# The output projection taken from PSUM by one VectorE addition instead of a ScalarE copy and a GpSimd addition

## The diff under test

The ScalarE copy from PSUM to `x2T` and the GpSimd addition of `x` in place go. One VectorE instruction reads the bank and `x` and writes `x2T`, and releases the bank. `z_tok w` waits for that release instead of a semaphore of GpSimd. VectorE's plan gets the eight pieces `x2 w`; nothing else in the plans is moved, and `PLAN` stays as it is.

```diff
         VECTOR_PLAN = """
-            conv_k 0, conv_v 0, norm 0, conv_q 0, scale 0, heads 0, conv_k 1, conv_v 1, lower 0, strict 0, first 0,
-            conv_q 1, second 0, lower 1, weigh 0, keep 0, conv_k 2, first 1, conv_v 2, sums 0, second 1, lower 2,
-            keep 1, weigh 1, normal 0, conv_q 2, first 2, sums 1, second 2, conv_k 3, normal 1, keep 2, lower 3,
-            weigh 2, weigh 3, first 3, sums 2, conv_v 3, normal 2, second 3, lower 4, conv_q 3, keep 3, sums 3,
-            first 4, second 4, normal 3, conv_k 4, spikes 0, lower 5, weigh 4, conv_v 4, keep 4, first 5, sums 4,
-            spikes 1, weigh 5, normal 4, second 5, lower 6, keep 5, sums 5, lower 7, conv_q 4, first 6, normal 5,
-            spikes 2, second 6, weigh 6, keep 6, spikes 3, sums 6, first 7, normal 6, second 7, weigh 7, sums 7,
-            spikes 4, normal 7, spikes 5, spikes 6, spikes 7"""
+            conv_k 0, conv_v 0, norm 0, conv_q 0, scale 0, heads 0, conv_k 1, conv_v 1, lower 0, strict 0, first
+            0, conv_q 1, second 0, lower 1, weigh 0, keep 0, conv_k 2, first 1, conv_v 2, sums 0, second 1,
+            lower 2, keep 1, weigh 1, normal 0, conv_q 2, first 2, sums 1, second 2, x2 0, conv_k 3, normal 1,
+            keep 2, lower 3, weigh 2, weigh 3, first 3, sums 2, conv_v 3, normal 2, x2 1, second 3, lower 4,
+            conv_q 3, keep 3, sums 3, first 4, second 4, normal 3, x2 2, conv_k 4, spikes 0, lower 5, weigh 4,
+            conv_v 4, keep 4, first 5, x2 3, sums 4, spikes 1, weigh 5, normal 4, second 5, lower 6, keep 5,
+            sums 5, lower 7, x2 4, conv_q 4, first 6, normal 5, spikes 2, second 6, weigh 6, x2 5, keep 6,
+            spikes 3, sums 6, first 7, normal 6, second 7, weigh 7, x2 6, sums 7, spikes 4, normal 7, x2 7,
+            spikes 5, spikes 6, spikes 7"""
         GPSIMD_PLAN = """
             head 1, norm 1, scale 1, output 0, head 2, strict 1, norm 2, head 3, root 0, strict 2, scale 2, root 1,
-            x2 0, mask 0, strict 3, x2 1, root 2, norm 3, strict 4, head 4, scale 3, x2 2, root 3, strict 5, norm 4,
-            x2 3, root 4, scale 4, strict 6, root 5, x2 4, strict 7, x2 5, root 6, x2 6, root 7, x2 7"""
+            mask 0, strict 3, root 2, norm 3, strict 4, head 4, scale 3, root 3, strict 5, norm 4,
+            root 4, scale 4, strict 6, root 5, strict 7, root 6, root 7"""
...
-            def add_residual(w):
-
-                evicted(pool, ("x2", w))
-                c = chunk_of(w)
-                at = w * WIN - CHUNKS[c][0]
-                pool.tensor_tensor(window(x2T, w), window(x2T, w), x_chunk(c)[:, :, :, at:at + WIN], ALU.add
-                                   ).then_inc(x2_ready, 1)
...
+            def add_residual(w):
+
+                wait_full(dve, ("x2", w))
+                c = chunk_of(w)
+                at = w * WIN - CHUNKS[c][0]
+                dve.tensor_tensor(window(x2T, w),
+                                  ring_bank(("x2", w))[:, 0:C].rearrange("p (a b t) -> p a b t", a=CB, b=B),
+                                  x_chunk(c)[:, :, :, at:at + WIN], ALU.add).then_inc(ring_free[AT["x2", w] % 2], 1)
...
-            def after_attention(w):
-                src = full(("x2", w))
-                freed(("x2", w), act.activation(window(x2T, w), src[:, 0:C].rearrange("p (a b t) -> p a b t", a=CB, b=B),
-                                                ACT.Copy))
...
             def z_tokens(g):
 
                 dst = take(("z_tok", g))
-                pe.wait_ge(x2_ready, g + 1)
+                evicted(pe, ("x2", g))
```

More of the change, by code:

```diff
@@ L191, in build @@
             "otok_ready"))
-        (x2_ready, lower_ready, sum_ready, root_ready, cond_ready) = map(sem, (
-            "x2_ready", "lower_ready", "sum_ready", "root_ready", "cond_ready"))
+        (lower_ready, sum_ready, root_ready, cond_ready) = map(sem, (
+            "lower_ready", "sum_ready", "root_ready", "cond_ready"))
         (wo_ready, pick_ready, map_ready, hid_ready, out_ready) = map(sem, (
@@ L440, in _ @@
             STEPS = {"head": next_head, "output": scale_output, "strict": strict_lower, "norm": key_norm, "scale": scale_keys,
-                     "root": root, "mask": mask_map_rows, "x2": add_residual}
+                     "root": root, "mask": mask_map_rows}
             for kind, n in pieces(GPSIMD_PLAN):
@@ L673, in _ @@
                      "first": lambda w: substitute(w, 0), "second": lambda w: substitute(w, 1), "weigh": weigh_scores,
-                     "keep": keep_state, "sums": sum_squares, "normal": normalise, "spikes": spikes}
+                     "keep": keep_state, "sums": sum_squares, "normal": normalise, "x2": add_residual, "spikes": spikes}
             for kind, n in pieces(VECTOR_PLAN):
@@ L891, in _ @@
                      "bs": spread_beta, "rs": spread_root, "heads": head_keys, "k_tok": tokens_of_keys, "gram": gram_tokens,
-                     "queries": head_queries, "answer_own": answer_squares, "oT": answer_channels, "x2": after_attention,
+                     "queries": head_queries, "answer_own": answer_squares, "oT": answer_channels,
                      "map": map_rows, "z_tok": z_tokens, "z": z_channels, "fc0": lambda g: hidden(g, 0), "fc1": lambda g: hidden(g, 1),
```

## The program it belongs to

```python
h = x @ W_base.T + b_base + lora(x, cond_8)
q, k, v = (silu(short_conv(h @ W.T, taps)) for W, taps in ...)
q, k = l2norm(q), l2norm(k)
for t in tokens:                                   # the delta rule, per head
    v_new = (v[t] - k[t] @ S) * beta[t]
    S = S + outer(k[t], v_new)
    o[t] = (q[t] / 4) @ S
o = o * rsqrt(mean(o * o) + eps) * o_norm_w
x2 = x + o @ Wo.T                                  # what the change touches
z = x2 @ (masked map mixed by cond_8).T + bias
y = square(relu(z @ W_fc.T)) @ W_proj.T
out = x2 + spikes(y) / 5                           # five steps with a threshold
```

## The kernel as it stood

| | before |
|---|---|
| time, median of 3 runs | 288.76 us (288.17 to 291.04) |
| span of the profiled execution, slowest core | 287.0 us (all cores 281.5 to 287.0) |
| TensorE busy | 232.7 us (81%) |
| VectorE busy | 209.8 us (73%) |
| ScalarE busy | 148.1 us (52%) |
| GpSimd busy | 124.6 us (43%) |
| chain that ended last | TensorE 38%, VectorE 30%, ScalarE 11%, GpSimd 10%, issue 7% |

### Its profile

How to read it: one execution, slowest core, us unless ns; L and a number is a source line. 1 busy time by engine, 2 the same in 40 slices (tenths; PEclk the granted TensorE clock), 3 DMA queues, 4 the chain that set the end, 5 groups by cost and what they waited for, 6 DMA issues and landing times.

```text
span 287.0 us, 8338 instructions; the slowest of 8 cores (281.5 to 287.0 us)
## 1 busy us (share of the span) xinstructions
PE 232.7 (81%) x3384; PEld 190.5 (66%) x3384; DVE 209.8 (73%) x511; ACT 148.1 (52%) x361; POOL 124.6 (43%) x267
## 2 busy tenths in 40 slices
PE   0596759739869799598599999899997959997882
PEld 0485548526648496377488997687795838886772
DVE  0025449995996999928697999896899989934423
ACT  0345693564955757817284388499331526415240
POOL 0000007444178789361779811586589504015100
PEclk9996886977968999879779999999999986999999
DMA  6996000000000000000000000000000000000000
GB/s 111 358 307 232 2 2 0 2 0 2 3 2 3 0 6 0 0 2 2 5 1 2 3 2 19 5 2 22 2 2 0 21 0 22 3 2 21 18 21 18
DMA packets 3926, 8.81 MB, mean 31 GB/s; under 512 B 688, under 2 KB 2352, under 8 KB 3504
## 3 DMA queue, kind: packets, MB, share of 16 engines
q1 hardware_dynamic: 3888, 8.28, 9.4%
HBM read 7.23 MB, written 1.05 MB: 29 GB/s over the span
## 4 chain that ended last, share of the span: by engine, by line
PE 38%; DVE 30%; ACT 11%; POOL 10%; issue 7%; DMA 2%; SPq 1%; DVEq 0%; ACTq 0%; POOLq 0%
DVE prod L577 9%; DVE acc L469 7%; PE banks L1165 6%; PE banks L1176 6%; DVE u_lane L583 5%; PE banks L1087 5%; ACT k_heads L789 3%; PE banks L946 2%; ACT q_heads L800 2%; PE banks L920 2%; DMA BsT<-w_bs 2%; PE banks L1146 2%; PE banks L929 2%; ACT acc L732 2%; PE banks L1100 1%
## 5 line engine op out<-in xcount | busy, mean ns | idle before, releaser
L469 DVE SCALAR_TENSOR_TENSOR acc<-pre,col,acc 128x256 f32<-128x256 f32 (+1 forms) x90 | 48.0, 600 | 13.6 <-ACT acc L732 13.6
L577 DVE TENSOR_TENSOR prod<-lower,u_lane 128x64 f32<-128x64 f32 (+7 forms) x128 | 52.3, 448 | 0.7
L583 DVE TENSOR_REDUCE u_lane<-prod 128x16 f32<-128x64 f32 (+7 forms) x128 | 42.7, 373 | 0.0
L1165 PE MATMUL banks<-region,WfcT 128*128 128x128 f32 x256 | 32.3, 288 | 1.6 <-ACT region L864 1.6
L1165 PEld LDWEIGHTS banks<-region,WfcT 128*128 128x128 f32 x256 | 31.4, 204 | 2.2 <-issue 2.2
L1176 PE MATMUL banks<-region,WprojT 128*128 128x128 f32 x256 | 31.8, 285 | 0.0
L1176 PEld LDWEIGHTS banks<-region,WprojT 128*128 128x128 f32 x256 | 30.9, 201 | 1.2 <-issue 1.2
L946 PE MATMUL banks<-yT,WqkvT 128*128 128x256 f32 (+1 forms) x120 | 28.7, 395 | 2.3 <-ACT yT L703 1.3
L946 PEld LDWEIGHTS banks<-yT,WqkvT 128*128 128x128 f32 x120 | 22.7, 228 | 7.4 <-issue 2.4
L800 ACT ACTIVATE q_heads<-qT,cst 128x256 f32<-128x256 f32 x64 | 26.4, 504 | 0.0
L1087 PE MATMUL banks<-state,qT 128*32 128x128 f32 x112 | 25.4, 393 | 0.0
(11 more groups left out here) (117 smaller groups left out, 446.1 us busy)
## 6 DMA issues: line engine op xcount, KB each, us to landing
region<-w_map SPq DMA_DIRECT2D x1, 2048.0 KB, 11.3
WfcT<-w_fc SPq DMA_DIRECT2D x1, 1024.0 KB, 14.8
WprojT<-w_proj SPq DMA_DIRECT2D x1, 1024.0 KB, 17.5
out<-region SPq DMA_DIRECT2D x8, 128.0 KB, 1.7
WqkvT<-w_qkv SPq DMA_DIRECT2D x3, 256.0 KB, 6.7
xT<-x SPq DMA_DIRECT2D x3, 256.0 KB, 6.3
xT<-x SPq DMA_DIRECT2D x2, 128.0 KB, 5.5
WbaseT<-w_base SPq DMA_DIRECT2D x1, 256.0 KB, 4.6
```

The costliest lines, as they stand in the source:

```text
L469: done[a] = tick(dve.scalar_tensor_tensor(out=part, in0=pre[:, c % 2, s, a * B:(a + 1) * B, k:k + n], scalar=taps[:, s, a, k:k + 1], in1=p ...
L577: made[h] = tick(dve.tensor_tensor(prod[:, h, :, :, 0:n], row.broadcast_to([P, MH // 2, BLK, n]), u[:, half[h], start:end].rearrange("p m ...
L583: done[h] = tick(dve.tensor_reduce(u[:, half[h], end - BLK:end], prod[:, h, :, :, 0:n], AX_X, ALU.add))
L1165: last = pe.matmul(dst[:, f * P:(f + 1) * P], WfcT[:, k, at:at + P], zT[:, k * P:(k + 1) * P], start=(k == 0), stop=(k == CB - 1))
```

## Forecast, written ahead of the run

Where the change acts, TensorE's fixed order and VectorE's were taken to bound the kernel by turns; window terms 2 + 3.5 + 13 + 5 + 1 - 2 = 22.5, less some slack about 21 us, gave 310 us, range 300 to 321.

## Measured

The kernel now needs 9.1% more time.

The kernel after takes 314.24 us (median of 4 runs, 314.11 to 315.54), the kernel before beside it 289.31 us (median of 4, 288.17 to 291.04). The ratio is 1.0915, 95% interval 1.0878 to 1.0952: 25 us slower.

The account below looks back on a forecast made before the run.

Parts of the forecast that it names:

- Window 2: VectorE reaches the addition only at 172.6, product done at 158.8; TensorE, busy nearly throughout, is held at the bank: plus 13 us.
- Window 0: Product at 107.7, VectorE free at 117.0; v 3 moves from 112.1 to 117.5, oT 1 comes about 2 us late.
- Window 1: The addition now stands behind normal 2 (140.3), z_tok 1 ran at 133.5; cross 3, gram 4, first hidden layer follow: plus 3.5 us.
- Window 5: Product at 225.6, VectorE there only at 234.6; fc1, z_tok and z, 3.3 us, are pushed ahead of add_state 6: plus 5 us.
- forecast sum of 22.5: Window costs added up in us: 2 + 3.5 + 13 + 5 + 1 - 2 = 22.5, before slack.
- Windows 3 and 4: Later windows of the kernel: window 3 costs 1 us, window 4 gains about 2.
- The slack taken off: Over the whole kernel: some slack lowers the summed 22.5 us to about 21 us.
- The work moved: Eight 0.4 us ScalarE copies and eight 0.8 us GpSimd additions go; VectorE gains 3.6 us in all: small either way.

## Looking back

### Why the prediction was right

Forecast was 310 us, with a range of 300 to 321; measured were 314.2 us against 289.3, 25 us slower. The main cause is the place of four additions in VectorE's fixed plan, mostly through the two shared PSUM banks: TensorE waits 36.6 us for VectorE's additions, 35.6 of them for these four. With only these four (windows 0, 1, 2 and 5) moved to just behind their products, on one chip, the kernel took 300.6 us where the changed kernel took 322.4 and the one before 293.4. That is 21.8 of 29.0 us. The delays below are counted on VectorE from the end of its triangular solve of window 2 (second 2) and add up to 28.1 us at its copy of the state in window 6 (keep 6). Names such as k 4 or z_tok 1 are pieces of TensorE's order with their chunk or window; z_tok is the one that reads the sum. Point by point:

**Window 2, forecast 13 us: 15.0.** The prediction had VectorE reach the addition only behind the solve of window 4 and the scaling of window 3, and TensorE wait for it before k 4, which uses the same bank. So it was: k 4 waited 13.42 us, and the solve of window 5, which needs gram 5 from behind that work, came 15.0 us further behind. The wait is 13.4 of these; behind it k 4 and the feed-forward product that follows (drive 0) ran 1.7 us longer (2.08 and 4.55 us instead of 1.16 and 3.74). Moving this one addition alone made the wait 0.30 us and brought keep 6 forward by 13.5 us. The step was to see that TensorE had no idle time from 159.2 to 173.25 us to catch up in, so that a wait there is passed on whole.

**Window 0, forecast 2 us: 2.0, in part by luck. Window 1, forecast 3.5 us: 4.3.** In window 0 v 3 waited 6.83 us for the bank. In window 1 z_tok waited 7.64 us for the sum. Part of both fell into time in which TensorE had waited anyway: before, it stood 1.29 us until second 2 ended and 2.26 us for normal 1 behind window 0's product, and 3.27 us for normal 2 behind window 1's. But the step by which window 0 was priced missed: oT 1 was to come about 2 us late and came 3.5 us late (124.07 instead of 120.55), as v 3 ran 5.59 us at a clock of 0.66 instead of 3.72 at full clock. About 1 us was made up at once, because before the work from oT 1 to queries 3 had itself run at 0.57, and 0.5 us more in the solve of window 3, where one pair of products took 0.75 us instead of 1.26 without GpSimd's addition of x2 1 beside it. In window 1, z_tok and the product behind it that VectorE waits for (cross 3) ran 1.5 us longer than before (1.96 and 1.91 us instead of 1.09 and 1.26).

**Window 5, forecast 5 us: 7.5.** The pieces pushed behind weigh 6 were counted at the times of the kernel before, 3.3 us together. After a pause of 7.68 us the first two of them ran slower: the first half-layer took 3.78 us where it takes 1.95, z_tok 1.96 where it takes 1.09. This term was sized too small, by those 2.7 us. The prediction had named a lower clock after idle time and put no figure to it. In windows 1, 2 and 5 together it made 1.5 + 1.7 + 2.7 = 5.9 us, about what the 28.1 us stand above the forecast sum of 22.5.

**Windows 3 and 4, forecast minus 1 us together: minus 0.6.** A wait of 1.06 us in window 3, and in window 4 the 1.57 us wait for GpSimd's addition gone.

**The slack taken off, 1.5 us: 2.8, for another reason.** Counted from the end of VectorE's solve of window 2, VectorE's last copy of the state (keep 6) is 28.1 us late, but the end of the span only 25.3 us. The view of windows shows it (from:to, length, busy us of PE, PEld, DVE, ACT, POOL, granted clock, DMA share, GB/s). First before, from add_state 6 over drive 4, then after, over the same pieces and the start of the next:

```profile
234.00:244.00 10.00, 9.85 (x194) 9.01 (x195) 9.00 (x30) 4.31 (x11) 3.14 (x13) 0.66 0.05 16
```

```profile
262.20:272.00 9.80, 9.80 (x222) 9.23 (x221) 8.25 (x28) 6.05 (x16) 3.05 (x12) 1.00 0.05 17
```

Before, drive 4 followed a pause of 2.85 us and took 5.48 us at a clock of 0.66; after, the pause lies earlier and drive 4 took 3.84 us at 1.00. From the start of add_state 6 to the end of drive 4 it was 9.9 us before and 6.9 us after, so the clock loss was moved and not only added.

**Not forecast: 1.6 us ahead of window 0.** With GpSimd's addition of x2 0 gone, GpSimd started its map products 0.34 us ahead of VectorE's last two solve products instead of 0.35 us behind them, and these took 5.32 us instead of 3.71. In the kernel before with eight spare VectorE additions, where GpSimd keeps its own, they took 3.70 us. This lies ahead of the point from which the 28.1 us are counted.

**The work moved was rightly priced as small.** 0.41 us of VectorE takes the place of 0.39 us of ScalarE and 0.78 us of GpSimd, and eight spare additions in the kernel before made no difference in time that could be seen (ratio 0.989, interval 0.976 to 1.0025). What the change did buy, a shorter path from product to sum, was worth 1.6 us in one place.

**Of the two things that became late, the bank is the larger.** With ScalarE's copy put back to free the bank and VectorE's addition left late, 8.1 of the 28.1 us at keep 6 remained, with TensorE waiting only at z_tok 1 and z_tok 5, which read the sum. The other 20 us came from products that have nothing to do with x2T and shared its bank.

The Trainium skill, Perfetto Trace Analysis, section "Matmuls", says that independent matmul groups should rotate through PSUM banks so that the eviction of one overlaps the next group's matmuls. The trace agrees: z 1 ran in the other bank at once, at 165.34 us. With two banks that covered the late eviction for one use, and the second use waited up to 13.42 us.

**What stays open.** With the four additions moved up the kernel is still 7.1 us above before. On the core with a clock of 0.928 about 2.6 us are left at keep 6; on one at 0.838 VectorE waits 12.9 us for the products instead of 5.7. Cores at a like clock of 0.825 to 0.842 are 7.6 us apart (289.9 us before, 297.5 with the four moved up), so the clock alone is not the reason. What share VectorE's waits for the products have in this was not parted.

### What to carry to other kernels

Whoever evicts a PSUM bank sets when the bank's next user may start, so moving an eviction to another engine means asking, for each piece, what stands ahead of it in that engine's order and what TensorE wants next from the same bank. One cheaper instruction in place of two, but at a late place, cost 25 us where its work was worth less than 3; with four of the eight put just behind the product that they wait for, the kernel was 7 us above before instead of 29. Read whether TensorE has idle time behind the wait: where it had, a part of the wait was absorbed (6.8 and 7.6 us became 2.0 and 4.3), and where it had none, all of it was passed on, with a slower clock on top (13.4 us became 15.0). And ask what an engine that is relieved will start earlier: GpSimd's map, begun 0.7 us earlier against VectorE's products, cost 1.6 us.

### What the runs showed of the hardware

The pauses here cost more than their length. Three stretches of the kernel after that follow waits of 7.64, 13.42 and 7.68 us (core 2; from:to, length, busy us of PE, PEld, DVE, ACT, POOL, granted clock, DMA share, GB/s):

```profile
143.00:149.00 6.00, 5.78 (x161) 3.34 (x162) 1.78 (x10) 0.38 (x1) 3.65 (x12) 0.50 0.01 3
```

```profile
179.00:185.40 6.40, 6.25 (x40) 6.25 (x41) 1.75 (x7) 0.90 (x3) 0.00 (x0) 0.71 0.01 3
```

```profile
255.00:262.20 7.20, 5.96 (x34) 4.34 (x34) 0.56 (x2) 1.61 (x3) 0.00 (x0) 0.57 0.00 0
```

The granted clock was 0.50, 0.71 and 0.57 there, so TensorE ran wholly or for a part at the lower of its two levels, 1.2 GHz; k 4 took 2.08 us instead of 1.16. The Trainium skill, TensorE: Matmul & The Clock Gate, section "What's actually happening", says that the throttled state is the default and activity releases it; the stretches behind the waits agree, and so does the granted clock of 1.00 from 185 to 200 us.

VectorE's elementwise instructions were much slower beside GpSimd's. The two products of 128x512 at the end of second 2 took 5.32 us together in the kernel after, where the same pair took 1.27 us in the solve of window 4. They ran while GpSimd multiplied the map of 128x1024 elements (GpSimd was busy for 4.78 of the 5.30 us from 110.10). Before, with the map begun 0.35 us behind the pair instead of 0.34 us ahead of it, the pair took 3.71 us. With x2 0 moved ahead of second 2 the map met the pair of 128x448 instead: that took 4.74 us where it takes 1.17, and the pair of 128x512 took 1.28. So the slow pair is the one beside the map, in each of these traces; no run left the map out.

Times of one kernel differ between comparisons. The kernel before took 289.3, 293.4 and 295.4 us in three of them, the latter two on two different chips, with a clock near 0.83 on many cores of these two and above 0.90 on all cores of the profiled execution of the first, and the changed kernel 314.2 and 322.4 us. Times in us carried from one comparison to another misled the expectations by 4 to 6 us; ratios (1.09 and 1.10) and cores at a like clock carried over better.
